# Scores released from the pace of the next item's passes, and placed ahead of a pass when both are ready

## The chip, the cores and the metric

One core of a Trainium2 chip runs the whole kernel. The metric is the device time of one execution in microseconds (us). Each kernel is built once and its instruction streams are fixed: every engine works off its own list in order and waits on semaphores.

## What is computed

A layer norm of `x` (4096 rows, 256 wide), then two branches that are added to `x`:

```python
xn = _layernorm(x, axis=-1)
# attention: 16 heads of 16, causal
scores = jnp.einsum('bhqd,bhkd->bhqk', q, k) * scale
scores = jnp.where(causal, scores, jnp.float32(-jnp.inf))
weights = jax.nn.softmax(scores, axis=-1)
out = jnp.einsum('bhqk,bhkd->bhqd', weights, v)
# ffn: a base projection and one expert of eight, chosen by a loss over the whole input
h = jax.nn.relu(jnp.einsum('btd,bdr->btr', x, Wd) + bd[:, None, :])
a = jnp.einsum('btr,brd->btd', h, Wu) + bu[:, None, :]
y = jnp.einsum('btd,bod->bto', a, Wc) + bc[:, None, :]
```

## The kernel before

**First block** (`layernorm_projections`, until about 115 us): layer norm, transposes, the q, k and v projections, the choice of the expert.

**Second block** (`attention`). The work is cut into 32 *items*: one chunk of 512 queries for one group of four heads. The chunks come in the order 2, 7, 6, 5, 4, 3, 1, 0, four items each (`ORDER`), so items 0 to 3 are chunk 2 and items 4 to 7 are chunk 7. An item of chunk `qc` has 4(qc+1) *steps* of 128 keys (`STEPS`): 12 for items 0 to 3, 32 for items 4 to 7, then 28, 24, 20, 16, 8 and 4. Its first four steps lie on the diagonal and are narrower. There are these kinds of work:

- A **pass** (`maxima`, line 1008, with a causal mask at line 1014 for the diagonal chunk) computes scores of 128 queries with TensorE, and VectorE reduces them to row maxima (line 1173). An item has two passes for each of its steps. They go through two slots of PSUM (`s1`): TensorE may be two passes ahead of VectorE. When an item's passes are done, VectorE combines and splits the maxima (`split_maxima`, lines 1194 to 1205) and two DMAs put them beside the queries (`place_maxima`). Only then can the item's scores be computed, since the maximum is subtracted in the score matmul.
- A **score pair** (`scores`, line 1033) fills two of three PSUM banks (`s2`) with transposed scores of two heads, and ScalarE takes the exponential of each (line 1107, four per step). A pair may be issued once the first bank of the pair before has been read.
- A **weighing** (`weigh`, line 1066) multiplies the exponentials of one step by the values, in two pieces of 256 columns, each 8 matmul instructions (fp32, four heads side by side). Five steps of exponentials are held (`PROBS`). VectorE takes an item's result over (`take_acc`, line 1211), inverts the sums (line 1215), and puts it back with a transpose (line 1222).
- A **fill** is feed-forward work: for each of 16 pieces of 256 rows one `hidden` (line 1039, four matmul instructions) and two `base` (lines 1047 and 1049, four and two instructions; 32 in all). Each goes through an `s2` bank and is read by ScalarE (lines 1112 and 1119).
- A **projection** (`project`, line 1023) is the output projection of 128 rows, added up by VectorE (line 1180).

**What sets the order.** The order of TensorE's work is written by a planner that runs when the program is built (`Plan.run`). It plays the engines forward with fixed durations (`Weights`) and at each turn picks a score pair, a pass, a piece of weighing or a fill. `score_at` and `unit_at` are the times at which the next score pair and the next pass could go; `score_due` and `unit_due` the times by which they must go if ScalarE and VectorE aren't to run dry. The lists of all engines, the places of SyncE's DMA issues (`queries_at`, `feeds_at`, `rest_at`) and the order on GpSimd follow from it. A fill is taken where neither a pass nor a score pair is made late by more than 0.5 us by the planner's durations (`W.late`). With all fills placed, the projections can begin.

Two rules in it are touched by the change. `in_pace` holds back an item's score pairs: the exponentials taken so far may not exceed the share of the next item's passes that are made, times the item's whole exponential time less 6.5 us (`lead`), by more than 2 us (`ahead`). It holds nothing back once the next item's passes are all made. And where a score pair and a pass could both go now, the one with the earlier due time goes first.

Of the kernel before, what the change touches and what calls it, by code (L numbers as in the profile page):

```python
# [23 lines left out]
J = 4  # L24
# [22 lines left out]
N_ITEMS = len(ORDER)  # L47
N_PAIRS = N_ITEMS // 2
STEPS = [NT * (qc + 1) for qc, _ in ORDER]
START = [sum(STEPS[:n]) for n in range(N_ITEMS + 1)]  # L50
N_STEPS = START[-1]
# [59 lines left out]
class Weights:  # L111
# [8 lines left out]
    exp_start, exp_column, exp_least = 121, 0.85, 220  # L120
    max_start, max_column = 70, 1.04
    split, rows = 1500, 4000
    lead, ahead = 6500, 2000
    take, invert, put = 640, 250, 640
    select, normalise = 650, 620
    add, project = 420, 1000
    hidden, base, copy, sum = 950, 1300, 385, 740
# [4 lines left out]
class Plan:  # L132
# [21 lines left out]
    def run(self):  # L154
        W, NEVER = Weights, 1e18
        steps = [(n, pos) for n in range(N_ITEMS) for pos in range(STEPS[n])]
        width = [CH - first_query(n, pos) for n, pos in steps]
        passes = deque((m, kc, t, r) for m, (qc, _) in enumerate(ORDER)
                       for kc in [*range(qc), None] for t in range(NT) for r in range(2))
# [12 lines left out]
        pair = step = part = 0  # L172
        in_row_tiles = True

        def exp_time(s):
            return max(W.exp_start + W.exp_column * width[s], W.exp_least)
# [6 lines left out]
        def columns(u):  # L183
            return 2 * (P * (u[2] + 1) if u[1] is None else CH)
# [1 line left out]
        def read_time(u):  # L186
            return W.add if u[0] is None else W.max_start + W.max_column * columns(u)

        def in_pace(h):


            n = steps[h // 2][0]
            if n + 1 == N_ITEMS or to_make[n + 1] == 0:
                return True
            whole = sum(exp_time(s) for s in range(START[n], START[n + 1])) * J
            done = sum(exp_time(s) for s in range(START[n], h // 2)) * J + (h % 2) * exp_time(h // 2) * 2
            made_part = 1 - to_make[n + 1] / columns_of[n + 1]
            return done <= made_part * max(whole - W.lead, 0) + W.ahead

        def at(times, index):  # L200
            if index < 0:
                return 0.0
            return times[index] + W.notice if index < len(times) else NEVER

        def foreseen(times, coming, index):
            if index < 0:
                return 0.0
            return (times[index] if index < len(times) else coming[index - len(times)]) + W.notice

        columns_of = {m: 0 for m in range(N_ITEMS)}  # L210
        for u in passes:
            columns_of[u[0]] += columns(u)
        to_make = dict(columns_of)

        while True:
            now = free["pe"]
# [12 lines left out]
            u, unit_at, unit_due = None, NEVER, NEVER  # L229
            ready = max(projections[0][0], rested.get(projections[0][1][1], NEVER)) if projections else NEVER  # L230
            if ready <= now and not (passes and self.units[-1][0] is None) or not passes and projections:
                u, length = projections[0][1], W.project
            elif passes:
                u, ready = passes[0], queries.get(passes[0][0], NEVER)
                length = W.row + W.score_column * columns(u) / 2 + W.mask * (u[1] is None)
            if u:
                unit_at = max(now, foreseen(read, read_at, len(made) - UNIT_SLOTS), ready)
                unit_due = dve_dry - length - W.score_latency - W.notice
            score_at, score_due = NEVER, NEVER
            if pair < 2 * N_STEPS and in_pace(pair):  # L240
                score_at = max(now, foreseen(drained, drain_at, len(placed) + 1 - SCORE_BANKS),
                               rows.get(steps[pair // 2][0], NEVER))
                score_due = act_dry - W.row - W.score_column * width[pair // 2] - W.score_latency - W.notice
            weigh_at, weigh_due, piece, whole = NEVER, NEVER, 0.0, 0
            if step < N_STEPS and step < pair // 2:
                n, pos = steps[step]
# [4 lines left out]
                whole = width[step]  # L251
# [4 lines left out]
                    - (pieces - part) * piece - W.score_latency - W.notice  # L256

            if score_at <= now and unit_at <= now:
                score_first = score_due <= unit_due
            else:  # L260
                score_first = score_at <= unit_at
            feed_at = score_at if score_first else unit_at
            behind = pair // 2 - step
            done = weigh_at + piece
# [5 lines left out]
            if fillers:  # L270
# [9 lines left out]
                done = fill_at + length  # L280
# [36 lines left out]
            if own:  # L317
                begin, _, kind, n = min(own)
# [3 lines left out]
            begin, engine, kind, n = min(work, key=lambda w: w[:2])  # L322

            if kind == "score":
# [5 lines left out]
                m = steps[(pair - 1) // 2][0] + Q_SLOTS  # L330
# [3 lines left out]
            elif kind == "unit":  # L334
# [3 lines left out]
                if u[0] is None:  # L338
                    projections.popleft()
                    length = W.project  # L340
                else:
                    passes.popleft()
                    to_make[u[0]] -= columns(u)
                    length = max(W.row + W.score_column * columns(u) / 2, 60) + (W.mask if u[1] is None else 0)
                free["pe"] = begin + length
                made.append(begin + length + W.score_latency)
            elif kind == "weigh":
# [5 lines left out]
                if part == pieces:  # L353
                    part = 0
                    weighed.append(begin + piece + W.score_latency)
                    n, pos = steps[step]
# [27 lines left out]
            elif kind == "read":  # L384
                u = self.units[len(read)]
# [913 lines left out]
```

## Time and profile before

| | us |
|---|---|
| median of 3 runs | 1567.03 |
| lowest, highest | 1563.68, 1568.26 |
| the profiled execution's own time | 1566.14 |
| its span in the profile | 1564.4 |

| engine | busy us | share of the span |
|---|---|---|
| PE (TensorE) matmul | 1478.5 | 95% |
| DVE (VectorE) | 1378.1 | 88% |
| ACT (ScalarE) | 1244.3 | 80% |
| POOL (GpSimd) | 125.7 | 8% |

Busy shares are averages over the span. Matmuls are pipelined and their ends are modelled, so that two that follow each other overlap in the rows; the distance of their starts is the better measure. PEclk is the share of its full clock that TensorE was granted.

### The profile page before, as it was taken

The numbers are of one execution on the slowest core, as the hardware profiler recorded it, in microseconds if no ns is written. First come the engines' busy times: TensorE is split into PE (matmuls) and PEld (weight loads), VectorE is DVE, ScalarE is ACT, GpSimd is POOL, SyncE is SP. The second block draws the span as 40 slices with busy tenths as digits, with TensorE's granted clock in tenths as the row PEclk, the third lists the DMA queues.
The fourth block names the chain that finished last, engine by engine and source line by source line (L and its number), as shares of the span: only waits on it lengthen the run. The fifth ranks groups of instructions, "written<-read, shape, count | busy, mean of one in ns | idle before, by whom it ended". The sixth has DMA issues, their size and how long they took to land.

```text
span 1564.4 us, 38813 instructions
## 1 busy us (share of the span) xinstructions
PE 1478.5 (95%) x15058; PEld 530.2 (34%) x15058; DVE 1378.1 (88%) x1693; ACT 1244.3 (80%) x2496; POOL 125.7 (8%) x197
## 2 busy tenths in 40 slices
PE   6989999999999999999999999999999999999987
PEld 3655234432232323233232332333323323333433
DVE  6538999889999999989999999999999999999842
ACT  4542885369898989989899988999888988988774
POOL 0002111200000000000000000000000000000112
PEclk9999999989999999999999999999999999999998
DMA  4997001210000000010000000000000001000000
GB/s 143 188 201 135 22 14 47 79 50 2 7 2 7 2 7 2 7 34 1 7 2 7 7 29 7 7 8 2 17 24 7 7 2 34 12 6 9 30 5 25
DMA packets 50176, 46.89 MB, mean 30 GB/s; under 512 B 7494, under 2 KB 49608, under 8 KB 49992
## 3 DMA queue, kind: packets, MB, share of 16 engines
q1 hardware_dynamic: 48762, 43.28, 11.8%
q8 instruction: 122, 2.00, 0.5%
q10 hardware_dynamic: 1234, 1.13, 0.2%
q14 instruction: 58, 0.48, 0.1%
HBM read 27.35 MB, written 16.78 MB: 28 GB/s over the span
## 4 chain that ended last, share of the span: by engine, by line
PE 73%; DVE 13%; ACT 4%; issue 2%; POOL 0%; POOLq 0%; ACTq 0%; DVEq 0%
PE acc L1066 31%; PE s L1008 18%; PE s L1033 17%; DVE maxes L1173 11%; ACT probs L1107 4%; PE s L1023 2%; PE s L1047 2%; PE s L1014 1%; PE s L1049 1%; PE s L1039 1%; DVE mrows L1205 1%; DVE o_t L1211 0%; DVE negmax L1194 0%; DVE mparts L1200 0%; DVE mparts L1199 0%
## 5 line engine op out<-in xcount | busy, mean ns | idle before, releaser
L1107 ACT ACTIVATE probs<-s 128x512 f32<-128x512 f32 (+3 forms) x2304 | 1168.6, 559 | 179.1 <-PE s L1033 123.4
L1173 DVE TENSOR_REDUCE maxes<-s 128x2 f32<-128x1024 f32 (+3 forms) x1152 | 1225.0, 1124 | 60.1 <-PE s L1014 27.5
L1066 PE MATMUL acc<-probs,v_sb 128*17 128x256 f32 (+2 forms) x8704 | 663.5, 384 | 5.7 <-DVE o_t L1211 5.5
L1033 PE MATMUL s<-q_st,k_st 50*128 50x512 f16 (+3 forms) x2304 | 431.0, 370 | 37.0 <-ACT probs L1107 34.5
L1008 PE MATMUL s<-k_st,q_st 48*128 48x512 f16 (+3 forms) x2304 | 429.3, 370 | 18.8 <-DVE maxes L1173 13.5
L1008 PEld LDWEIGHTS s<-k_st,q_st 48*128 48x128 f16 x2304 | 118.7, 93 | 408.4 <-issue 403.4
L1066 PEld LDWEIGHTS acc<-probs,v_sb 128*17 128x17 f32 x8704 | 153.7, 96 | 261.5 <-issue 211.4
L1033 PEld LDWEIGHTS s<-q_st,k_st 50*128 50x128 f16 x2304 | 111.7, 93 | 256.2 <-ACT probs L1107 224.4
L1144 POOL TENSOR_SCALAR_AFFINE_SELECT probs<-probs 128x512 f32<-128x512 f32 x128 | 81.6, 637 | 1075.4 <-ACT probs L1107 1075.1
L1014 PE MATMUL s<-mask,ident_b 64*128 64x128 bf16 x1024 | 72.3, 218 | 0.0
L857 PE MATMUL qk_ps<-late,wqkv 128*128 128x512 f32 x128 | 61.6, 626 | 4.3 <-DVE stage L811 3.1
L1211 DVE STREAM_TRANSPOSE o_t<-acc 128x512 f32<-128x512 f32 x32 | 22.6, 707 | 41.4 <-PE acc L1066 41.0
L811 DVE TENSOR_TENSOR stage<-qk_ps,stage 128x512 f16<-128x512 f32 x32 | 21.5, 688 | 39.8 <-ACT stage L701 39.7
L1014 PEld LDWEIGHTS s<-mask,ident_b 64*128 64x128 bf16 x1024 | 50.4, 96 | 17.1 <-issue 0.5
L1119 ACT ACTIVATE feed<-s 128x256 f32<-128x256 f32 x32 | 12.2, 384 | 48.0 <-PE s L1049 47.9
L701 ACT ACTIVATE stage<-qk_ps 128x512 f16<-128x512 f32 x32 | 19.0, 595 | 31.6 <-PE qk_ps L857 21.8
L1023 PE MATMUL s<-w_out,late 128*128 128x256 f32 x128 | 36.7, 415 | 3.9 <-DVE late L1222 3.1
L1151 POOL TENSOR_TENSOR feed<-feed,x_again 128x256 f32<-128x256 f32 x32 | 23.2, 726 | 194.2 <-ACT feed L1119 193.6
L1047 PE MATMUL s<-wbase,late 128*128 128x256 f32 x128 | 37.0, 413 | 0.2 <-ACT hT L1112 0.2
L857 PEld LDWEIGHTS qk_ps<-late,wqkv 128*128 128x128 f32 x128 | 25.0, 202 | 30.5 <-issue 25.1
L1136 POOL TENSOR_TENSOR o_pair<-o_t,l_rec 128x256 f32<-128x256 f32 x32 | 19.9, 621 | 159.6 <-DVE l_rec L1215 159.6
L864 PE MATMUL vb_ps<-wqkv,late 128*128 128x256 f32 x128 | 28.9, 379 | 0.0
(81 smaller groups left out, 322.2 us busy)
## 6 DMA issues: line engine op xcount, KB each, us to landing
qk_parts<-stage SPq DMA_DIRECT2D x32, 256.0 KB, 3.9
k_st<-qk_parts SPq DMA_DIRECT2D x48, 128.0 KB, 5.9
q_st<-qk_parts SPq DMA_DIRECT2D x144, 32.0 KB
x_sb<-in_x SPq DMA_DIRECT2D x8, 512.0 KB, 8.2
x_again<-in_x SPq DMA_DIRECT2D x32, 128.0 KB, 2.3
rest_scratch<-feed SPq DMA_DIRECT2D x32, 128.0 KB, 1.7
late<-rest_scratch SPq DMA_DIRECT2D x8, 512.0 KB, 3.9
out<-late SPq DMA_DIRECT2D x32, 128.0 KB, 1.7
```

The lines of the kernel that those rows point to most:

```text
L857: last = mm(qk_ps[:, u % 2, :], wqkv[:, h, u * P:(u + 1) * P], xnT[:, h, c * CH:(c + 1) * CH], start=(h == 0), stop=(h == 1))
L864: last = mm(vb_ps[:, t, 0:C], xnT[:, h, at:at + P], wqkv[:, h, 2 * C:3 * C], start=(h == 0), stop=(h == 1))
L1008: last = mm(s1[:, slot + par, 0:n], q_at(SK, par, m, r, t * P, P), k_at(SK, par, 2 * g + r, at, n), start=True, stop=kc is not None)
L1014: last = mm(s1[:, slot + par, n - P:n], ident[rows, i, :], mask[rows, i, :], start=False, stop=(i == 1))
L1023: last = mm(s1[:, slot, 0:C], on[:, at, t * P:(t + 1) * P], w_out[:, i, :], start=(i == 0), stop=(i == 1))
L1033: mm(s2[:, (b + par) % SCORE_BANKS, q0:CH], k_at(SM, par, 2 * g + r, kc * CH + i * P, P), q_at(SM, par, n, r, q0, CH - q0), start=True, st ...
L1047: mm(s2[:, b % SCORE_BANKS, 0:C], kept.xnT[:, h, at:at + P], kept.wbase[:, h, :], start=(h == 0), stop=False)
L1066: last = mm(acc[32 * j:32 * j + VW, a:b], v_sb[:, kc * NT + i, g * J + j, :], probs[:, mu % PROBS, j, a:b], start=(pos == 0 and a == q0), ...
L1107: nc.scalar.activation(probs[:, mu % PROBS, j, q0:CH], s2[:, b % SCORE_BANKS, q0:CH], ACT.Exp, scale=scale).then_inc(drained, 1)
L1144: nc.gpsimd.affine_select(out=sq, in_=sq, compare_op=ALU.is_ge, fill=0.0, base=0, pattern=[[0, J], [1, P]], channel_multiplier=-1).then_in ...
L1151: nc.gpsimd.tensor_tensor(feed[:, f % FEEDS, :], feed[:, f % FEEDS, :], x_again[:, f % FEEDS, :], ALU.add).then_inc(feed_ready, 1)
L1173: v.tensor_reduce(out=dst, in_=s1[:, slot:slot + 2, 0:n], axis=AX.X, op=ALU.max).then_inc(s1_read, 1)
```

## The change

`in_pace` and what it needs (`lead`, `ahead`, `columns_of`, `to_make`) are taken out, and a score pair goes ahead of a pass whenever both could go at once. Nothing that is computed changes, and no instruction is added or removed; the order in which the planner writes them does.

```diff
-    lead, ahead = 6500, 2000
...
-        def in_pace(h):
-
-
-            n = steps[h // 2][0]
-            if n + 1 == N_ITEMS or to_make[n + 1] == 0:
-                return True
-            whole = sum(exp_time(s) for s in range(START[n], START[n + 1])) * J
-            done = sum(exp_time(s) for s in range(START[n], h // 2)) * J + (h % 2) * exp_time(h // 2) * 2
-            made_part = 1 - to_make[n + 1] / columns_of[n + 1]
-            return done <= made_part * max(whole - W.lead, 0) + W.ahead
-
...
-
-        columns_of = {m: 0 for m in range(N_ITEMS)}
-        for u in passes:
-            columns_of[u[0]] += columns(u)
-        to_make = dict(columns_of)
...
-            if pair < 2 * N_STEPS and in_pace(pair):
+            if pair < 2 * N_STEPS:
...
             if score_at <= now and unit_at <= now:
-                score_first = score_due <= unit_due
+                score_first = True
             else:
                 score_first = score_at <= unit_at
...
-                    to_make[u[0]] -= columns(u)
```

## Rows read from the trace of the kernel before

**Rows 1.** Windows, all engines: start:end, length, busy us and instructions, PEclk.

```profile
158.00:241.80 83.80, 77.72 (x870) 26.53 (x874) 79.99 (x99) 70.88 (x147) 10.34 (x16) 0.98 0.04 13
241.80:270.00 28.20, 27.98 (x234) 12.68 (x226) 25.31 (x24) 13.50 (x32) 7.44 (x11) 1.00 0.18 55
270.00:300.00 30.00, 29.58 (x176) 15.45 (x176) 25.54 (x22) 11.29 (x25) 6.54 (x9) 1.00 0.26 80
300.00:326.00 26.00, 22.16 (x170) 8.55 (x169) 21.05 (x28) 9.10 (x18) 2.17 (x3) 0.74 0.21 67
401.50:476.20 74.70, 72.56 (x808) 21.97 (x810) 73.38 (x75) 66.91 (x128) 3.17 (x5) 1.00 0.02 5
551.40:626.20 74.80, 72.80 (x782) 21.74 (x782) 72.48 (x74) 66.92 (x128) 3.17 (x5) 0.98 0.02 4
626.20:1441.40 815.20, 790.68 (x8776) 255.02 (x8774) 779.62 (x870) 723.24 (x1409) 50.72 (x80) 1.00 0.04 11
1500.00:1551.00 51.00, 40.27 (x422) 13.96 (x420) 8.11 (x17) 39.30 (x96) 15.77 (x25) 0.92 0.04 12
```

**Rows 2.** Windows of the exponentials alone (line 1107, ScalarE).

```profile
185.60:212.30 26.70, 23.59 (x48) 1.00 0.03 10
241.80:270.00 28.20, 10.26 (x24) 1.00 0.18 55
270.00:300.00 30.00, 5.61 (x11) 1.00 0.26 80
300.00:326.00 26.00, 7.60 (x14) 0.74 0.21 67
```

**Rows 3.** Timeline of TensorE and its weight loads in the steady part.

```profile
500.88 0.39 PE L1033 MATMUL s<-q_st,k_st 50*128 50x512 f16 x2
501.20 0.62 PE L1066 MATMUL acc<-probs,v_sb 128*17 128x256 f32 x8
501.76 0.39 PE L1008 MATMUL s<-k_st,q_st 48*128 48x512 f16 x2
502.02 0.10 PEld L1033 LDWEIGHTS s<-q_st,k_st 50*128 50x128 f16 x2 [0.17 <-ACT probs L1107]
502.03 0.39 PE L1033 MATMUL s<-q_st,k_st 50*128 50x512 f16 x2
```

**Rows 4.** Timeline of VectorE and ScalarE at the ends of items' passes and scores.

```profile
318.34 1.23 DVE L1173 TENSOR_REDUCE maxes<-s 128x2 f32<-128x1024 f32 x1 [1.37 <-PE s L1014]
319.60 0.37 DVE L1194 TENSOR_REDUCE negmax<-maxes 128x16 f32<-128x128 f32 x1
324.53 2.36 DVE L1173 TENSOR_REDUCE maxes<-s 128x2 f32<-128x1024 f32 x2 [1.03 <-PE s L1008]
326.62 1.74 ACT L1107 ACTIVATE probs<-s 128x512 f32<-128x512 f32 x3 [2.47 <-PE s L1033]
546.51 0.38 DVE L1194 TENSOR_REDUCE negmax<-maxes 128x16 f32<-128x128 f32 x1
552.55 1.74 ACT L1107 ACTIVATE probs<-s 128x512 f32<-128x512 f32 x3 [1.34 <-PE s L1033]
678.81 0.35 DVE L1194 TENSOR_REDUCE negmax<-maxes 128x16 f32<-128x112 f32 x1
```

**Rows 5.** Windows of the base fills' first four instructions (line 1047, TensorE).

```profile
118.00:158.00 40.00, 15.54 (x52) 0.94 0.73 139
158.00:241.80 83.80, 1.13 (x4) 0.98 0.04 13
241.80:270.00 28.20, 6.78 (x24) 1.00 0.18 55
270.00:300.00 30.00, 11.31 (x40) 1.00 0.26 80
300.00:326.00 26.00, 2.26 (x8) 0.74 0.21 67
```

**Rows 6.** Timeline of VectorE in the first stretch of fills, where no score runs.

```profile
125.54 3.49 DVE L1173 TENSOR_REDUCE maxes<-s 128x2 f32<-128x1024 f32 x3 [0.59 <-PE s L1008]
129.21 1.23 DVE L1173 TENSOR_REDUCE maxes<-s 128x2 f32<-128x1024 f32 x1 [0.18 <-PE s L1008]
131.03 3.49 DVE L1173 TENSOR_REDUCE maxes<-s 128x2 f32<-128x1024 f32 x3 [0.59 <-PE s L1008]
```

**Rows 7.** Timeline of TensorE, score pairs beside projections of the first output pair.

```profile
341.19 0.39 PE L1033 MATMUL s<-q_st,k_st 50*128 50x512 f16 x2
341.93 1.10 PE L1023 MATMUL s<-w_out,late 128*128 128x256 f32 x4
342.97 0.39 PE L1033 MATMUL s<-q_st,k_st 50*128 50x512 f16 x2
```

## The prediction

> **What bounds the kernel now.** The page puts TensorE at 95%, VectorE at 88% and ScalarE at 80% busy, which says little here: all three are near a limit, and which one is it changes with time. So I read the windows first, cut at the items' ends [rows 1], then the exponentials alone in the same windows [rows 2], then timelines at a few points.
>
> The reader is to see four stretches. *158 to 241.8 us*, items 0 to 2: VectorE is busy 79.99 of 83.80 us. *241.8 to 326 us*, item 3 with the 64 passes of item 4: VectorE is idle 2.89 + 4.46 + 4.95 = 12.3 us in 84.2 us, while the 48 exponentials of item 3 (24 + 11 + 14 in the windows, one straddling) are spread over the whole stretch; item 1 took 26.7 us for as many [rows 1, 2]. This is where the hold works. *326 to 551 us*: an item takes about 74.7 us and VectorE is busy 73.38 of them; the scores of item 7 begin at 552.55, 6.0 us after the end of its passes at 546.51 [rows 1, 4]. So VectorE's chain of passes sets the time up to there. *After 551 us* the passes are ahead: those of item 9 are complete at 678.81, and item 8's scores, which began at 626.2 (the window's cut), still run [rows 1, 4]; by 1500 us the passes are over and 96 exponentials are left [rows 1]. There the chain of score pairs sets the end.
>
> The steady timeline tells what limits that chain [rows 3]. One round is a pass (501.76), a score pair (502.03) and a piece of weighing; pairs start at 500.88 and 502.03, so a round is 1.15 us (1.14 before rounding). The pair's weight load has waited 0.17 us for an exponential: it goes when its bank is free and no sooner. The pass went 0.27 us before it, when the score pair could not yet go.
>
> **The change part by part.**
>
> *The tie rule.* It acts only when both could go at once. In the steady round the pass comes up first and the score pair still waits for ScalarE [rows 3], so there is nothing to decide and I cost it at nothing. The cover is the bank wait. If it were gone, a pass would come later by a score pair's time on TensorE; I take 0.27 us for it, the distance from pass to pair [rows 3]. The lower bound is a gain: ScalarE is kept fuller by the same 0.27 us each time. Both ends are small unless the tie is frequent.
>
> *The hold on items 4 and later.* By its formula it lets an item's exponentials end 6.5 - 2.0 = 4.5 us after the next item's passes. Item 6's end (551.4, the window's cut) lies 4.9 us behind item 7's passes (546.51), so it hardly holds there; item 8's end lies over 12 us behind 678.81, the passes being ahead for good, and it holds nothing [rows 1, 4]. If it did hold, in items 4 to 6, VectorE's chain would still set the next start. Cost 0, with 1 us either way (the 1.34 us gap at 552.55 bounds it [rows 4]).
>
> *The hold on item 3.* This is the whole of the change. The 24 score pairs and the weighings of item 3 move forward, to run from 241.8 us at the rate of the items before: about 27 us as item 1's [rows 2], to 269 us. What moves with them: `take`, `invert` and `put` of item 3 on VectorE (some 1.6 us, only moved), the masking and the normalising on GpSimd, which is busy 2 to 7 us in each of these windows [rows 1], and on SyncE's queue the query load of item 11, which waits for item 3's last score pair and now stands close before the maxima DMAs of item 4; it gets away from them. No wait is added on any queue.
>
> What is left after 269 us is passes and fills. The base fills of this stretch number (24 + 40 + 8) / 4 = 18, hence 9 rounds of two base fills and one hidden [rows 5]. The trace has such a stretch already: at 118 to 158 us 13 base fills ran with passes and no scores [rows 5]. There a round repeats every 131.03 - 125.54 = 5.49 us and leaves VectorE idle for 0.59 + 0.18 = 0.77 us [rows 6]. So:
>
> - 27.2 us of scores, weighings and passes at the idle rate of 158 to 241.8 us, (83.80 - 79.99) / 83.80 = 4.5%: 1.2 us [rows 1];
> - 9 rounds of fills at 0.77 us: 6.9 us [rows 6], taking 9 x 5.49 = 49.4 us, until about 318.4 us;
> - the end of the passes and the start of item 5's: 0.8 us, my estimate from what is left at 300 to 326 us when rounds and the two longest stalls are taken off (4.95 - 1.37 - 1.03 - two rounds of 0.9 = 0.75) [rows 1, 4].
>
> Together 8.9 us of idle VectorE where 12.3 us are now: 3.4 us less. Passes are conserved, VectorE's chain sets the time until 551 us, and behind it the score chain starts earlier by as much, so 3.4 us come off the end. What is late next is the same as now, the passes up to item 7, then the banks. Against the profiled execution: 1566.14 - 3.4 = 1562.7 us; that one lies 0.9 us under the median, so for the median 1567.03 - 3.4 = **1563.6 us**.
>
> The fills need cover too. They are hidden by the wait for item 4's maxima, but only until item 4's scores, now at 326.62 [rows 4], then about 323 us. The rounds end at 318.4: 5 us to spare, not quite one round.
>
> Here a rule of the Trainium skill speaks against the change. The row: the fills, fp32 work that ScalarE hardly sees, now run mixed with held scores, and VectorE loses 2.89 + 4.46 us of 58.2 there, 12.6% [rows 1], against 0.77 of 5.49, 14.0%, in the pure rounds [rows 6]. The page "Perfetto Trace Analysis", section "Optimization Strategy", says that where the most-contended engine changes over time, interleaving the regimes may be faster. By it the mixed stretch is the better one, and the two rates lean that way per unit of time; but pure rounds are fewer, since 27 us go at 4.5%. By the rule alone nothing would be gained.
>
> **The rivals.**
>
> *A, the fills run over (slower).* The planner places them only where they make nothing late; if scores come first and weighings of item 3 take the gaps, some rounds are left when item 4's scores begin, in the part where TensorE has no room. Price: around a projection, four matmul instructions like a hidden fill, the score pairs lie 342.97 - 341.19 = 1.78 us apart in place of 1.15 [rows 3, 7], so 0.63 us; a base fill has six, half as much again, about 0.95 us by that measure. A round left over costs 0.63 + 2 x 0.95 = 2.5 us, less the 0.77 it would have cost: 1.8 us. The gain is used up at 1.9 rounds; at 4.5 rounds, half of them, it is 8.1 us: 1571.7 us. For it: the margin of 5 us. Against it: the fills go out one after another whenever no score pair can [rows 5, 6].
>
> *B, nearly all idle time goes (faster).* If the held scores were what broke up the rounds, and fills fit as scores do, the whole 84.2 us runs at 4.5%: 3.8 us idle, 8.5 us less, 1558.5 us. Against it: the pure rounds show their 0.77 us without any score [rows 6].
>
> *C, the clock takes the gain (no change).* At 300 to 326 us the granted clock is 0.74 [rows 1], so for 26 x 0.26 / 0.5 = 13.5 us TensorE stood at the lower of its levels, 1.2 GHz, after the fills had ended; the stalls of 1.37 and 1.03 us are in it [rows 4]. My sum lets these go, since the fills now run to 318 us. If the low stretch only moves behind them, onto item 4's first scores, the 2.4 us come back: 1.0 us less than now, 1566.0 us. The Trainium skill, "TensorE: Matmul & The Clock Gate", "HAM oscillation", describes this: a wait lets the clock fall, and the work behind it starts slow. The trace agrees as far as 0.74 goes.
>
> *D, scores first starve the passes (slower).* If the tie came up in every fifth pair of items 4 to 7 (256 pairs), 51 passes would be 0.27 us late on a chain with 1.3 us of idle time in 74.7 [rows 1, 3]: 13.8 us, less the 3.4: 1577 us. It passes no change from one pair in 20. Against it: the bank wait.
>
> **How the numbers follow.** Forecast 0.42 (its own range 1560.5 to 1566), A 0.18, B 0.19, C 0.17, D 0.04. The planner writes every order after 242 us anew, so choices in the 815 us from item 8 to item 23 may fall differently [rows 1]; I allow 0.3% of them, 2.5 us either way, an estimate. The range runs from B, 1558, to A, 1571.5. About 0.3%, or 4.7 us, is what a measurement of this kernel can tell from no change; that is 1562.3 to 1571.7. Faster: B and the lower part of the forecast and C, 0.19 + 0.10 = 0.29. Slower: the far half of A, D and the drift, 0.16. The same: 0.55.
>
> **What would show it.** Right: the exponentials of item 3 end near 269 us; 9 rounds follow with about 5.5 us each and VectorE idle 0.59 and 0.18; item 4's first exponential comes near 323 us; from there each item as long as before. A shows as base fills after 323 us; B as rounds without the 0.59; C as a clock under 1.00 after 318 us and stalls in item 4; D as passes behind score pairs in the steady round, and items 4 to 7 over 75 us long. The prediction is wrong if an item after 551 us changes its length by more than 1 us, for then it isn't item 3 that counts.

## The result and the profile after

| | before | after |
|---|---|---|
| median of 20 runs, us | 1567.89 | 1561.12 |
| lowest, highest | 1563.17, 1584.67 | 1548.29, 1564.78 |
| ratio to before (95% interval) | | 0.9936 (0.9915 to 0.9958) |
| profiled execution, us | 1566.14 | 1556.86 |
| its span | 1564.4 | 1555.1 |
| PE, DVE, ACT busy us | 1478.5, 1378.1, 1244.3 | 1472.2, 1376.2, 1244.3 |

By the ratio the changed kernel is 0.64% faster, some 10 us, where 3.4 us were forecast; the medians of these 20 runs each lie 6.8 us apart, the means 10.0. Two repeats gave 0.9942 (0.9919 to 0.9964) and 0.9942 (0.9920 to 0.9965). The amount of work is the same: 38813 instructions on both pages of the profile.

The stretch in which the hold worked, all engines, in the changed kernel (columns as in rows 1):

```profile
241.80:270.00 28.20, 27.72 (x306) 8.89 (x307) 27.92 (x27) 23.79 (x49) 3.16 (x5) 1.00 0.04 10
270.00:300.00 30.00, 29.26 (x152) 15.62 (x150) 26.42 (x25) 6.37 (x16) 7.83 (x11) 1.00 0.30 94
300.00:326.00 26.00, 22.01 (x142) 12.59 (x144) 22.68 (x28) 7.39 (x18) 6.42 (x9) 0.99 0.25 80
```

Its exponentials alone:

```profile
241.80:270.00 28.20, 23.79 (x49) 1.00 0.04 10
270.00:300.00 30.00, 0.00 (x0) 1.00 0.30 94
300.00:326.00 26.00, 3.11 (x7) 0.99 0.25 80
```

All of item 3's exponentials are done by 270 us, none falls in 270 to 300, and VectorE is idle for 0.28 + 3.58 + 3.32 = 7.2 us, not 12.3 [rows 1, 2]. The granted clock of the last window is 0.99, where it was 0.74 [rows 1]; that window ends just as the clock falls for 3.4 us, at 325.6 us, which the part on the clock below takes up. VectorE's timeline in the rounds of fills, and ScalarE at item 4's first exponential:

```profile
290.98 3.49 DVE L1155 TENSOR_REDUCE maxes<-s 128x2 f32<-128x1024 f32 x3 [0.59 <-PE s L990]
294.65 1.23 DVE L1155 TENSOR_REDUCE maxes<-s 128x2 f32<-128x1024 f32 x1 [0.18 <-PE s L990]
296.46 3.49 DVE L1155 TENSOR_REDUCE maxes<-s 128x2 f32<-128x1024 f32 x3 [0.59 <-PE s L990]
...
313.46 1.23 DVE L1155 TENSOR_REDUCE maxes<-s 128x2 f32<-128x1024 f32 x1 [0.74 <-PE s L996]
315.39 1.23 DVE L1155 TENSOR_REDUCE maxes<-s 128x2 f32<-128x1024 f32 x1 [0.70 <-PE s L996]
316.65 0.36 DVE L1176 TENSOR_REDUCE negmax<-maxes 128x16 f32<-128x128 f32 x1
...
322.52 3.10 ACT L1089 ACTIVATE probs<-s 128x512 f32<-128x512 f32 x6 [2.11 <-PE s L1015]
```

The round is the one of rows 6: 5.48 us, idle 0.59 and 0.18. Item 4's first exponential comes at 322.52 us, 323 was forecast.

So the step about item 3 holds, and yet the total doesn't. The next table cuts the profiled spans at the first exponential of items 3, 4, 7, 21, 24 and 28, by the timelines of ScalarE, in us. In brackets stands how long TensorE's clock was at its lower level, 1.2 GHz, in that stretch, by the clock records behind PEclk. The order of TensorE's work before item 3 is the same in all kernels but e9, where item 2 differs, so column one shows what chance alone does.

| profile | to 3 | 3 to 4 | 4 to 7 | 7 to 21 | 21 to 24 | 24 to 28 | 28 to end |
|---|---|---|---|---|---|---|---|
| before | 241.8 (13.7) | 84.8 (13.7) | 225.9 (3.4) | 778.2 (10.2) | 110.6 (0) | 75.2 (0) | 47.8 (13.7) |
| after | 242.2 (10.2) | 80.3 (0) | 225.0 (3.4) | 776.6 (6.8) | 108.1 (0) | 74.0 (0) | 48.9 (17.1) |
| e1, after again | 242.5 (17.1) | 80.3 (0) | 228.3 (13.7) | 775.2 (3.4) | 108.1 (0) | 74.0 (0) | 48.0 (13.7) |
| e11, after, third | 239.8 (6.8) | 83.4 (6.8) | 225.0 (3.4) | 776.5 (6.8) | 109.3 (3.4) | 74.0 (0) | 51.3 (20.5) |
| e2, hold out | 243.1 (17.1) | 80.3 (0) | 226.2 (10.2) | 776.7 (6.8) | 113.4 (6.8) | 76.5 (3.4) | 47.8 (14.1) |
| e3, tie rule only | 246.1 (23.9) | 85.9 (17.1) | 228.2 (10.2) | 776.5 (6.8) | 108.1 (0) | 74.0 (0) | 48.9 (17.1) |
| e4, hold at item 3 only | 243.7 (3.4) | 84.5 (10.2) | 226.8 (6.8) | 778.2 (10.2) | 112.2 (3.4) | 76.4 (3.4) | 47.7 (13.8) |
| e5, repeats in passes | 242.6 (13.7) | 85.0 (3.4) | 226.9 (6.8) | 776.5 (6.8) | 113.4 (6.8) | 76.5 (3.4) | 47.8 (14.0) |
| e8, throw-away work | 239.7 (6.8) | 88.0 (10.2) | 227.2 (6.8) | 778.2 (10.2) | 112.2 (3.4) | 76.4 (3.4) | 48.4 (13.7) |
| e12, hold until fills end | 239.3 (6.8) | 81.3 (1.6) | 229.3 (15.5) | 775.1 (3.4) | 110.7 (0) | 75.2 (0) | 47.9 (13.7) |
| e6, takes of 4, 9 | 244.9 (20.5) | 80.3 (0) | 224.6 (3.4) | 774.1 (3.4) | 108.1 (0) | 74.0 (0) | 48.2 (14.2) |
| e7, takes of 9, 17, 18 | 239.0 (6.8) | 80.3 (0) | 227.5 (10.2) | 772.1 (3.4) | 112.3 (0) | 74.8 (3.4) | 48.6 (17.7) |
| e9, takes of 1, 4, 9 | 242.5 (13.7) | 80.2 (0) | 225.7 (6.8) | 772.6 (0) | 108.1 (0) | 74.0 (0) | 48.1 (13.7) |
| e10, hold out, take of 21 | 242.6 (17.1) | 80.3 (0) | 226.3 (10.2) | 778.2 (10.2) | 109.5 (0) | 77.7 (6.8) | 48.6 (17.1) |

The 9.3 us between the spans before and after are 4.5 in "3 to 4", 0.9 in "4 to 7", 1.6 in "7 to 21", where the order of work is the same and only the clock differs, and 3.7 from 21 to 28, less 0.4 at the beginning and 1.1 at the end. The 4.5 us have two parts. From item 3's first exponential to the end of item 4's passes it takes 77.8 us before and 74.4 after, 3.4 less; from there to item 4's first exponential it takes 7.0 and 5.9. In that second part the kernel before still has item 3's last score pairs and weighings on TensorE, at the lower clock.

### The profile page after: what moved, and what is told of

Read it like the earlier page. It is cut to its first block, busy times and chain, and to the rows that moved or that the text cites. A ratio compares the mean times of both kernels' runs of the same rounds, so it can differ in the third digit from the quotient of the medians.

```text
span 1555.1 us, 38813 instructions
## 1 busy us (share of the span) xinstructions
PE 1472.2 (95%) x15058; PEld 529.8 (34%) x15058; DVE 1376.2 (88%) x1693; ACT 1244.3 (80%) x2496; POOL 125.4 (8%) x197
## 4 chain that ended last, share of the span: by engine, by line
PE 74%; DVE 13%; ACT 3%; issue 2%; POOL 0%; POOLq 0%; ACTq 0%; DVEq 0%
PE acc L1048 32%; PE s L990 18%; PE s L1015 17%; DVE maxes L1155 11%; ACT probs L1089 3%; PE s L1005 2%; PE s L1029 2%; PE s L996 1%; PE s L1031 1%; DVE mrows L1187 1%; PE s L1021 0%; DVE o_t L1193 0%; DVE negmax L1176 0%; DVE mparts L1181 0%; DVE mparts L1182 0%
## 5 line engine op out<-in xcount | busy, mean ns | idle before, releaser
L990 PE MATMUL s<-k_st,q_st 48*128 48x512 f16 (+3 forms) x2304 | 425.5, 368 | 19.3 <-DVE maxes L1155 14.2
L1015 PEld LDWEIGHTS s<-q_st,k_st 50*128 50x128 f16 x2304 | 111.3, 93 | 256.8 <-ACT probs L1089 225.7
L1162 DVE TENSOR_TENSOR late<-s,late 128x256 f32<-128x256 f32 x32 | 13.5, 423 | 17.4 <-PE s L1005 16.6
```

The source lines that it names most:

```text
L990: last = mm(s1[:, slot + par, 0:n], q_at(SK, par, m, r, t * P, P), k_at(SK, par, 2 * g + r, at, n), start=True, stop=kc is not None)
L1015: mm(s2[:, (b + par) % SCORE_BANKS, q0:CH], k_at(SM, par, 2 * g + r, kc * CH + i * P, P), q_at(SM, par, n, r, q0, CH - q0), start=True, st ...
```

## Experiments

**The two halves, and the hold cut in two.** e1 is the changed kernel again. e2 takes out the hold alone, e3 changes the tie rule alone, e4 leaves the hold on for item 3 only.

```diff
# e2, on the changed kernel
-                score_first = True
+                score_first = score_due <= unit_due
# e3, on the kernel before
-                score_first = score_due <= unit_due
+                score_first = True
# e4, on the kernel before
-            if n + 1 == N_ITEMS or to_make[n + 1] == 0:
+            if n != 3 or n + 1 == N_ITEMS or to_make[n + 1] == 0:
```

> The changed kernel itself, beside its two halves. Theory 1 (two parts): the hold's removal gives about 5 us, all of it between the first exponential of item 3 and that of item 7 (310.8 us before, 305.3 in the changed kernel's profile), and the tie rule about 3 us, from the first exponential of item 21 to the end of the span (233.7 before, 231.0 after). Between those two points the order of TensorE's work is the same in both kernels, and the length (778.1 before, 776.6 after) differs only by the clock's low stretches. So 7 to 9 us less than before: 1559 to 1561. Theory 2 (only the hold counts, the rest of the 9.3 us between the two profiles was the clock's luck): 5 us less, 1562.

> The hold is taken out, the old tie rule stays. Theory 1: 5 us less than before (ratio 0.997): item 3 to item 7 in 305 to 306 us, item 21 to the end as before, 233 to 234 us. Theory 2: the same time as the changed kernel, within 1 us, for the tie rule is worth nothing. My recorded sum gave 3.4 us for this part.

> The hold stays, and a score pair goes first wherever both could go. The order of TensorE's work is that of the kernel before up to item 20 and that of the changed kernel from item 21 on. Theory 1: 3 us less than before (ratio 0.998), item 21 to the end in 230 to 231.5 us. Theory 2: the time of before within 1 us, 233 to 234 us for that stretch.

> The hold works on item 3 alone, and is off for items 4 to 6; the old tie rule stays. If all that the hold costs is in item 3 (my recorded step, 0 with 1 us either way for items 4 to 6), the time is that of before within 1 us and item 3 to item 7 takes 310 to 311.5 us. The rival: the holds near the ends of items 4 to 6 cost the 1.6 us by which the sum of 3.4 fell short of the 5 measured, so it takes 309 us.

| kernel | median us | ratio to before (95%) | mean granted clock |
|---|---|---|---|
| before, same chip, 35 runs | 1568.74 | | 0.9804 |
| e1, after again, 12 runs | 1560.39 | 0.9942 (0.9919 to 0.9964) | 0.9851 |
| e2, hold out, 12 | 1561.48 | 0.9960 (0.9936 to 0.9983) | 0.9848 |
| e3, tie rule only, 12 | 1564.96 | 0.9978 (0.9949 to 1.0008) | 0.9798 |
| e4, hold at item 3 only, 12 | 1568.83 | 1.0000 (0.9978 to 1.0023) | 0.9798 |

Theory 1 stands by the stretches. The totals alone don't decide: the medians of e1 and e2 lie 1.1 us apart, about where theory 2 put them, and their intervals overlap. One stretch missed: e2 takes 237.7 us from item 21 to the end, not 233 to 234, with 24.3 us of low clock there against 13.7 in the profile before. The parts, 0.40% and 0.22%, sum to 0.62%, and the whole is 0.58%. The interval of e3 reaches 1, so its ratio alone doesn't show the tie rule's gain; the stretches do. From item 21 to 28 the three profiles with the new rule and no low clock there take 182.1 us (after, e1, e3), and the two with the old rule and no low clock take 185.8 and 185.9 (before, e12). Behind item 28 the two rules are alike at equal low clock: with about 14 us of it the old one takes 47.7 to 48.4 us and the new one 48.0 to 48.2 (e1, e6, e9). From item 21 to the end the profile before has 233.7 us, e1 230.2, and after and e3, with 17.1 us of low clock at the end, 231.0.

The hold costs its time at item 3 alone: e4 is the time of before, and when the planner is run with the hold out for item 3 only, it writes the order of e2, piece for piece on TensorE.

The last column wasn't in my sum. Without the hold the runs have a higher granted clock, 0.985 in place of 0.980; over 1565 us that is some 14 us less at half the clock (0.0045 x 1565 / 0.5), which is about the length of the low stretch of rows 1. Over the 35 runs of before, the time falls by 1.03 us for each 0.001 of clock.

**Is it the low clock or the mixing?** The low stretch lies at 311 to 325 us in the kernel before, behind the last fill. In the 10 us ahead of it (301 to 311) TensorE is busy for 7.55 us and waits for VectorE several times, 0.98 us at the longest. Two kernels keep the hold and its order and give TensorE more to do there. e5 issues the matmuls of 16 passes three times into the same slot; e8 puts two throw-away matmuls behind each of 14 passes into the bank that the next pair overwrites. What the added matmuls write is overwritten.

```diff
# e5, in maxima
+                copies = 3 if m == 4 and (kc is None or kc == 6 and t == 3) or m == 5 and kc == 0 and t < 3 else 1
+                for copy in range(copies):
...
# e8, behind maxima
+                            if m == 4 and (kc is None or kc == 6 and t == 3) or m == 5 and kc == 0 and t < 2:
+                                bank = PLAN.place[h // 2, 2 * (h % 2)]
+                                wait(pe, drained, bank + 1 - SCORE_BANKS)
+                                for _ in range(2):
+                                    mm(s2[:, bank % SCORE_BANKS, :], q_at(SK, 0, m, 0, 0, P),
+                                       k_at(SK, 0, 0, 0, CH), start=True, stop=True)
```

> The kernel before, order unchanged, but the 16 passes around the end of the fills (the last two of item 4 on a whole chunk, its eight on the diagonal, the first six of item 5) issue their matmuls three times into the same slot, so TensorE isn't left idle between the last fill and item 4's scores. Extra work, no change of result. Clock theory: the low stretch of 10 to 17 us that each profile with the hold in shows between the first exponentials of items 3 and 4 is TensorE's idleness, and it goes; that stretch falls from 84.5-85.9 us to about 82.4 (by the 1.37 + 1.03 us of stalls in it), the mean granted clock of the runs rises from 0.980 towards 0.985, the runs above 1573 us get rare, and the median falls by 2 to 4 us. The remaining 2 us to the 80.3 us without the hold are then the mixing of scores and weighings into the rounds of fills. The rival (mixing alone): the clock is only a mark of it, the stretch stays above 84 us and the time at that of before.

> The kernel before, order unchanged, with two throw-away matmuls of 512 columns behind each of the last two whole passes of item 4, its eight diagonal passes and the first four of item 5, into the score bank that the next pair overwrites; the result is the same. In the run before this one the repeats stood inside the passes and delayed them; here they stand behind them. Clock theory: the low stretch of 10 to 17 us between the first exponentials of items 3 and 4 goes, and with it the two longest stalls of VectorE (1.37 and 1.03 us): that stretch takes 82.4 us, not 84.5 to 85.9, and the mean granted clock of the runs rises by 0.003 or more. Rival: the stalls are the held scores and weighings that stand between the last passes; with a full clock the stretch stays at or above 84 us.

e5: 1566.64 us, ratio 0.9998 (0.9969 to 1.0026), clock 0.985 against 0.982 for before in that session. e8: 1577.16 us, ratio 1.0061 (1.0039 to 1.0084), clock 0.978 against 0.981. The last window of each, e5 first, then e8:

```profile
300.00:326.00 26.00, 23.62 (x224) 11.31 (x226) 21.59 (x27) 9.10 (x18) 2.81 (x4) 0.93 0.19 64
```

```profile
300.00:326.00 26.00, 24.47 (x176) 10.14 (x176) 19.20 (x25) 7.85 (x16) 1.45 (x2) 0.80 0.17 59
```

e5 raised the clock (0.93 against 0.74) and gained nothing: its repeats stand in front of VectorE's reductions. Its stretch, 85.0 us, is where the rival put it, but the added work has a cost of its own that isn't known. e8 failed outright: TensorE was busy for 24.47 of 26 us, the clock still low for 10.2 us, and VectorE idle for 6.8. Neither settles the share of the clock. The busy time can't be taken for activity here, since the rows themselves grow at the lower clock: sixteen weighing instructions span 1.91 us in the low stretch of the kernel before, and 1.06 at the full clock (the last row under "Where the tie rule's gain is").

```profile
315.63 1.91 PE L1066 MATMUL acc<-probs,v_sb 128*17 128x256 f32 x16
```

So the third attempt adds no work. e12 lifts the hold once the last fill is placed; the rounds of fills stay mixed with held scores, and only the last five pairs and their weighings move forward.

```diff
-            if n + 1 == N_ITEMS or to_make[n + 1] == 0:
+            if not fillers or n + 1 == N_ITEMS or to_make[n + 1] == 0:
```

> The kernel before, with the hold of item 3 lifted once the last fill is placed. No work is added: the rounds of fills stay mixed with held scores as before, and only the last five score pairs and their weighings come earlier, into the stretch of 307 to 320 us where TensorE was left idle. Clock theory: TensorE has work there, the low stretch of 10 to 17 us between the first exponentials of items 3 and 4 goes or shrinks to 3.4 us, that stretch takes 82 to 82.5 us (84.5 to 85.9 with the hold, 80.3 without), the mean granted clock of the runs rises by 0.003 or more over that of before (0.980 to 0.982) and the median falls by 3 to 4 us. The rest to the kernel without the hold, 2 us, is the mixing of the rounds. Rival (mixing alone): the stretch stays above 84 us and the clock at that of before. Second rival: the low stretch only moves behind the released scores, to 318 us and on, and the gain in the stretch is under 1 us.

Measured: 1564.22 us, ratio 0.9966 (0.9946 to 0.9986), clock 0.984 against 0.981 for before in that session. "3 to 4" takes 81.3 us, less than the 82 to 82.5 expected. VectorE's timeline at the end of item 4's passes:

```profile
305.00 3.82 DVE L1173 TENSOR_REDUCE maxes<-s 128x2 f32<-128x1024 f32 x4 [0.59 <-PE s L1008]
309.01 5.80 DVE L1173 TENSOR_REDUCE maxes<-s 128x2 f32<-128x256 f32 x7 [0.20 <-PE s L1014]
314.85 0.37 DVE L1194 TENSOR_REDUCE negmax<-maxes 128x16 f32<-128x128 f32 x1
```

The stalls of 1.37 and 1.03 us [rows 4] are gone, and 3.5 of the 4.5 us are had with the rounds still mixed. The mixing is worth the other 1.0 us (81.3 to 80.3), the last held pairs between item 4's last passes included. The 1.6 us of low clock in e12's stretch don't explain it: item 4's passes end at 314.85 us, 75.5 us behind item 3's first exponential against 74.4 in e2, and the clock falls only at 319. The second rival is partly right too: that low stretch lasts 10.2 us, on item 4's first scores, and "4 to 7" is 229.3 us, 3 to 4 us over before and after.

**The same order at two clocks.** e11 is the changed kernel once more, on another chip.

> The changed kernel on the same chip as the three others: 0.994 of the time before. From the first exponential of item 3 to that of item 4 80.3 us without low clock, from 21 to 28 182.1 us.

1558.89 us, ratio 0.9942. "21 to 28" took 183.3 us with 3.4 us of low clock in it, not 182.1. And "3 to 4" took 83.4 us, not 80.3, with 6.8 us of low clock from 309 us on. Its window, and its VectorE at the last two passes of item 4:

```profile
300.00:326.00 26.00, 22.09 (x124) 12.41 (x122) 20.25 (x27) 6.42 (x15) 5.25 (x8) 0.87 0.20 63
```

```profile
312.49 1.23 DVE L1155 TENSOR_REDUCE maxes<-s 128x2 f32<-128x1024 f32 x1 [2.20 <-PE s L996]
316.10 1.23 DVE L1155 TENSOR_REDUCE maxes<-s 128x2 f32<-128x1024 f32 x1 [2.39 <-PE s L996]
```

The same two instructions stalled for 0.74 and 0.70 us in the profile after. Order and work are the same, so 6.8 us of low clock cost 3.1 us here. This is the clean measure that e5 and e8 were meant to be, and it came by chance. It also shows that the hold's removal doesn't guarantee the clock: of the eight profiles without the hold, this is the only one with a low stretch between items 3 and 4.

**Where the tie rule's gain is.** With the old rule TensorE waits at the start of items 22 and 23: their first weighing needs the `take` of the item before, which stands behind a pass on VectorE. The kernel before, at item 22's end, where the clock is full:

```profile
1408.53 3.67 DVE L1173 TENSOR_REDUCE maxes<-s 128x2 f32<-128x1024 f32 x3
...
1412.12 0.71 DVE L1211 STREAM_TRANSPOSE o_t<-acc 128x512 f32<-128x512 f32 x1
...
1412.97 1.06 PE L1066 MATMUL acc<-probs,v_sb 128*17 128x256 f32 x16 [1.16 <-DVE o_t L1211]
```

e10 leaves the old rule and puts the take of item 21 ahead of a pass that would start just before it is ready. Its list names items 21 and 22; with 21 alone the planner writes the same order, and item 22's take comes earlier by itself. e6, e7 and e9 do the same on the changed kernel for other items.

```diff
+    patience, patient = 300, (4, 9)
...
-            if len(read) < len(made):
+            held = len(read) < len(made) and any(
+                kind == "take" and n in W.patient and
+                max(free["dve"], ready) <= max(free["dve"], made[len(read)] + W.notice) + W.patience
+                for ready, _, kind, n in duties)
+            if len(read) < len(made) and not held:
```

> The old tie rule, no hold, and only the take of item 21 is put ahead of a pass; orders differ from the kernel without the hold in items 22 and 23 alone. Theory: the tie rule's gain from item 21 on is that two weighings no longer wait for a take behind a pass (1.01 and 1.24 us), and the rest of it is finer order: from the first exponential of item 21 to that of item 28, 185.8 us where no low clock falls in it, now 183.5, and 182.1 with the tie rule. Rival: the stalls are covered by the score banks, and the stretch stays at 185.8 us or above.

> On the changed kernel: where the taking over of the result of items 4 and 9 would be ready within 0.3 us of VectorE's next pass, the planner puts it ahead of that pass. Theory (a weighing that waits for a take behind a pass stalls TensorE by 1.0 to 1.2 us, at five items in the changed kernel's and the repeat's profiles: 4, 9, 17, 18, and 21 and 22 before the tie rule): the stalls after items 4 and 9 go, orders from item 11 on are the same, and the time is 1.5 to 2.3 us less than the changed kernel's, near 1558.5. Rival: in these items VectorE's passes or the banks set the pace, and the time given back is lost again within the item: no difference.

> The same for items 9, 17 and 18. The first exponential of item 7 to that of item 21 is 775.2 to 776.7 us in the four profiles with 3.4 to 6.8 us of low clock. Theory: three stalls of 1.23 us go, 772 to 773 us for that stretch. All order from item 18 on is written anew, so the stretch from 21 to the end may lose what this gains. Rival: the stretch stays at 775 us.

> The changed kernel with the takes of items 1, 4 and 9 ahead of a pass that would start just before. Those of 4 and 9 took 1 to 2.5 us off; if the theory of the stalled take holds for item 1 as well, there is 0 to 1 us more: 1554 to 1558, the fastest kernel of this study. Rival: in items 1 to 3 VectorE's passes set the pace, so nothing more comes.

TensorE's waits for `take` in e2 and e10 (us in total, times, longest):

```profile
PE acc L1048 <- DVE o_t L1193: 5.5, 5, 1.2
```

```profile
PE acc L1053 <- DVE o_t L1198: 3.4, 3, 1.1
```

- e10: 1559.93 us, ratio 0.9943 (0.9921 to 0.9964). Two waits and 2.1 us of them are gone, but "21 to 24", where both lay, falls only from 110.6 to 109.5, and the tie rule has 108.1. Half of the removed stalls comes off the time. Its "24 to 28" has 6.8 us of low clock and can't be compared.
- e6: 1555.10 us, ratio 0.9938 (0.9915 to 0.9961). "7 to 21" takes 774.1 us where e1 with the same low clock has 775.2: 1.1 us for one stall of 1.23. "4 to 7" is 224.6 against 225.0.
- e7: 1556.52 us, ratio 0.9942 (0.9921 to 0.9963). "7 to 21" takes 772.1 us, 3.1 less than e1's, for three stalls of 1.23. But "21 to 24" is 112.3 where the changed kernel has 108.1, without low clock in either: the order from item 18 on is another, and it loses 4.2 us.
- The ratios of e6 and e7 can't be told from the 0.9942 of the changed kernel; what they gain shows in the stretches alone.
- e9: 1554.84 us, ratio 0.9920 (0.9897 to 0.9943), beside 1558.89 and 0.9942 for the changed kernel on the same chip. It has the lowest ratio here, from 6 runs. Its interval overlaps that of the changed kernel, and "3 to 4" (80.2) and "to 3" show nothing for item 1, so what the third take adds isn't shown.

## Why the prediction was wrong

**The tie rule: the step that failed.** It was costed at nothing because in the steady round the score pair waits for its bank while the pass can go [rows 3]. That holds for the round, and the planner's lists in e2 and e3 differ in no item from 7 to 20. But a tie isn't rare: played through, the planner of the kernel before comes 233 times to a turn in which both could go, in nearly every item. In 229 of them the old rule puts the score pair first as well. The other four lie in items 21 and 24, so the order changes from item 21 on, and that is worth 3.7 us up to item 28 (185.8 to 182.1). None of my timelines came from there. With the hold out the tie also decides three turns in item 4; no run tells what these are worth. Both ends that I gave the cost lay at 0.27 us for each tie, but a single tie bears on every choice after it, and the price of an edit to a greedy planner isn't the sum of its ties. That the new order is the better one is luck as far as the prediction goes: the drift of 2.5 us that I allowed "either way" was near the size, and was left out of the forecast.

**The hold on item 3: the right mechanism, a term too small.** Exponentials until 269 us: they ended at 269.07. Nine rounds with 0.77 us idle each, 6.9 us: VectorE's idle time from there to the end of item 4's passes is 6.9 us in the profile after. The sum fits better than the picture. Only the rounds in the middle are those of rows 6, the two longest stalls (0.74 and 0.70) lie on the last diagonal passes, and the last fill ends at 320.0 us, not 318.4, 2.0 us ahead of item 4's first score pair, where 5 were forecast. Scores, weighings and passes at the idle rate of items 0 to 2: 1.2 us forecast, 0.28 found; that rate contains masked passes and a low stretch of clock, and item 3's part has neither. End of the passes: 0.8 us forecast, none found beside the rounds. That term was also misread: it took off two rounds at 0.9 us, but [rows 5] has 8 / 4 = 2 base fills in that window, one round, which by the same working would have left 1.8 us and a forecast of 2.4. Sum 8.9 forecast, 7.2 found, and the stretch came out 4.5 us shorter, not 3.4. In the runs the hold's removal is worth 0.40%, 6.3 us (e2). That is more again; the mean clock is higher too (0.9848 against 0.9804), but how the rest divides isn't shown.

**The hold on items 4 to 6: right.** e4 has ratio 1.0000, against the expected rival, which wanted 309 us from item 3 to 7; it took 311.3, with as much low clock as before (17.0 and 17.1 us).

**The clock: C was right in kind and wrong in size.** Rival C had the low stretch moving behind the fills, onto item 4's first scores, and taking most of the gain back. A part of it does move: in all eight profiles without the hold the clock falls within 3.1 us behind item 4's first exponential, for 3.4 to 6.8 us, in the profile after from 325.6 to 329.0 us. But more of it goes than moves. Between the first exponentials of items 3 and 4 the profiles with item 3's hold unchanged have 10.2 to 17.1 us of low clock (before, e3, e4), and of the eight without it only e11 has any (6.8); from item 3 to 7 the three have 17.0 to 27.3 us together, the eight 3.4 to 13.7. My sum did let the two stalls of the profile go, 2.4 us. What it couldn't see is that the one profiled execution, at 0.983, was a good one for the kernel before: the 35 runs of e1's session average 0.9804, 2.7 us more by their slope. The page "TensorE: Matmul & The Clock Gate" of the Trainium skill, section "HAM oscillation", tells of a wait that brings the clock down and of work behind it that starts slow. The trace agrees in part: ahead of the fall at 325.6 us in the profile after TensorE was busy for 1.90 of 3.5 us, and item 4's scores behind it ran at the lower clock. But in neither kernel's profile is there one long wait ahead of the fall, only several of under 1 us.

**The rule on interleaving.** The page "Perfetto Trace Analysis" of the Trainium skill, "Optimization Strategy", spoke for the mixed stretch. The measurement decides against it here: mixing costs 1.0 us (e12 against e2). My reading, which no run tests, is that a pair or a weighing within a round comes on top of what the fills already keep from VectorE's two slots.

**The rivals.** A didn't happen: the last fill ends before item 4's scores. B's time, 8.5 us less, was near the measured one by luck: the rounds kept their 0.77 us. D didn't happen: "4 to 7" isn't longer. My sign of being wrong, an item after 551 us that changes its length by more than 1 us, did come up, at item 22 (37.3 to 35.8 us) and item 24 (20.6 to 19.4). But it is a weak sign: item 10, whose order is the same, goes from 66.3 to 64.8 us with the clock alone. Of the range, 1558.0 to 1571.5, and the chance of 0.29 for faster: a forecast that leaves every later choice of a planner at nothing needs more room on both sides than 2.5 us.

**What stays open.** How the 3.5 us that e12 gained divide between the clock and the held work that stood between the last passes. The three profiles with the hold's order take 84.5, 84.8 and 85.9 us with 10.2, 13.7 and 17.1 us of low clock; drawn on to none, that is about 82.3, so some 2.5 us for the clock and 1.0 for the order. This is an estimate from three points at 0.2 us for each us of low clock, where e11 against after has 3.1 for 6.8; at that rate the clock would account for all of it. e5 and e8, which should have measured it, cost too much themselves. Open too is why the tie rule's order from item 21 on is better, beyond the two stalls, which are worth 1.1 of its 3.7 us.

## What to carry to other kernels

A pacing rule that spreads work over a gap costs time where the other work of that gap is already full, and can leave an engine idle behind it when that work ends early; let it lapse when the filler runs out. When an edit changes a rule of a planner, look for the places where its condition could be true, the last and shortest stages above all, and not at the steady round alone; better, run the planner both ways and compare what it writes before anything is timed. And cut the profiles at common points of the work, with the low-clock time of each stretch beside it: with that, differences of 1 us could be read from single profiles whose totals differ by 4 us from run to run.

## What the runs showed of the hardware

- TensorE's clock falls to 1.2 GHz in 8 to 15 places of each profiled execution. Low for 3.4 us between the first exponentials of items 0 and 3, where all kernels but e9 have the same order, it costs 1.5 us (84.6 us in before, e4 and e6, 83.1 in the nine with none), and low for 6.8 us it costs 2.6 (85.7 in e1).
- The changed kernel's 20 runs lie between 1548.29 us (clock 0.992) and 1564.78 (0.983), and most of that goes with the clock, 1.4 us for each 0.001; e2's 12 runs have 1.2. Not all of it does: e11's slowest run, 1572.84 us, had 0.984.
- A stretch with TensorE busy for 24.47 of 26 us by the rows had the low clock for much of it (0.80, e8), and one with 22.09 had 0.87 (e11). The rows of the same matmuls are longer at the lower clock (1.91 us in place of 1.06 for sixteen), so their busy time doesn't tell which clock was granted.
